# The logarithm and the exponential of the second layer on two chunks an instruction

## The chip, the cores and the metric

The kernel runs on one core of a Trainium2 chip. The metric is the device time of one execution in microseconds (us). Three runs of the kernel before took 3851.35, 3826.15 and 3860.42 us (median 3851.35). One more execution was profiled.

## The reference

The input holds 16 images of 64 channels and 256x256 pixels in float32. Two layers follow one another, each added to its own input:

```
x = x + sobel(gn(x))                    # layer 0
x = x + conv(gn(x))                     # layer 1
gn(v):    per group of two channels: (v - mean) / sqrt(var + 1e-5)
sobel(v): sqrt(gx*gx + gy*gy + 1e-8), two 3x3 filters on each channel
conv(v):  exp(E^T . log(relu(v) + 0.1)) + bias   # E is 64x64, over the channels
```

A mean and a variance over a whole image stand at the head of both layers. So nothing of layer 1 of an image can start before layer 0 of that image is complete.

## The kernel before, in words

An image lies in SBUF as 128 partitions (64 channels, upper and lower half) by 32 **chunks** of 1024 columns (four rows of 256 pixels). The kernel's `CH` is 32. The images are worked on one after the other, and each engine has its own program, ordered by semaphores that are waited for by count. A wait such as `final >= n*CH + k - 3` means that chunk k-4 of image n has been finished.

Each image has two phases. **Phase A** (layer 0) adds pairs of rows on GpSimd (line 243), boxes and differences on VectorE (lines 341 and 360), squares and roots on ScalarE (lines 500 to 514) and differences on TensorE (lines 593 to 603). It ends with the sums for the second normalization (`y_stats`, lines 405 to 420).

**Phase B** (layer 1) takes each chunk through five steps:

- GpSimd, `clamp` (line 250): clamps chunk k of the image into a work buffer `logs[k % 4]`. The wait for `mixed` keeps it from overwriting a buffer that TensorE has not read (chunk k-4).
- ScalarE, `log` (line 544): takes the logarithm in place, with a scale and a bias that are one value per partition each.
- TensorE, `mix_channels` (line 630): the 64x64 product, two matrix multiplications of 512 columns, into `psum[k % 4]`. In the trace a float32 multiplication shows as two instructions, so a chunk has four. It waits for `logged` of its chunk and for `final` of chunk k-4, whose PSUM buffer it reuses.
- ScalarE, `exp` (line 548): takes the exponential in place in PSUM.
- VectorE, `add_exp` (line 424): adds it onto the chunk of the image and raises `final`.

ScalarE's order before the change is log 0, log 1, exp 0, log 2, exp 1, and so on (lines 560 to 572). VectorE does more in phase B than `add_exp`: it takes the statistics of the next image's chunks (`chunk_stats`, line 294, two instructions a chunk). Three late chunks are done ahead of `add_exp` 0 (`FILL` is 4, and one more lies within `y_stats`), one each follows `add_exp` 0 to 5, none follows 6 to 9, and from chunk 10 on (`LAG` is 10) one each follows again, on chunks that have just been loaded. Behind chunk 30 the last two are done, the statistics are aggregated (`x_aggregate`, line 303), and `add_exp` 31 and the group means end the image. In the last image there is no next one, and no statistics are taken.

SyncE issues the transfers. `store` (line 171) waits for `final` of both chunks of a pair and writes 1 MB to memory. `replace` (lines 204 to 210) waits until the store of a pair has landed, loads the next image's pair into its place (line 154) and then issues the store two pairs on. Two stores are under way at most, and SyncE works through the pairs in order. In the last image only the stores are left.

Of the kernel before, what the change touches and what calls it, by code (L numbers as in the profile page):

```python
# [5 lines left out]
F32 = mybir.dt.float32  # L6
ALU = mybir.AluOpType
ACT = mybir.ActivationFunctionType

P = 128  # L10
ROWS = 4
# [7 lines left out]
def build(nc, x, exp_param, bias, eye, neg_eye, group_mean, out):  # L19
    W = 256  # L20
    N = ROWS * W
    IMAGES, PAIRS, _, _ = x.shape
    C = P // 2
    CH = 2 * PAIRS
# [17 lines left out]
    with ExitStack() as ctx:  # L42
        def sb(name, shape):
            return ctx.enter_context(nc.sbuf_tensor(name, shape, F32))

        def ps(name):
            return [ctx.enter_context(nc.psum_tensor(f"{name}{u}", [P, N], F32)) for u in range(4)]

        def sem(name):
            return ctx.enter_context(nc.semaphore(name))  # L50

        image = sb("image", [P, (HALF + 2) * W])
        pair_sum = sb("pair_sum", [P, 2, ROWS, W + 2])
        box = sb("box", [P, RING * ROWS, W + 1])
        work = [sb(f"work{i}", [P, N])[:] for i in range(2)]
        top_box = sb("top_box", [P, 1, W + 1])
        late = sb("late", [P, LATE * N])
        plus = sb("plus", [P, P])
# [3 lines left out]
        bias_sb = sb("bias_sb", [P, 1])  # L62
        eps_sobel = sb("eps_sobel", [P, 1])
# [5 lines left out]
        sx = sb("sx", [P, 4])  # L69
# [6 lines left out]
        log_var = sb("log_var", [P, 1])  # L76
        scale_y = sb("scale_y", [P, 1])
        log_bias = sb("log_bias", [P, 1])
        psum = ps("psum")

        p_buf = work
        top_pair = work[1][:, 0:W + 2].rearrange("p (r w) -> p r w", r=1)
        box_flat = box.rearrange("p r w -> p (r w)")
        pair_flat = pair_sum.rearrange("p u r w -> p u (r w)")
        logs = [work[0], work[1], pair_flat[:, 0, 0:N], pair_flat[:, 1, 0:N]]

        const_in = sem("const_in")
        const_set = sem("const_set")
# [21 lines left out]
        q_squared = sem("q_squared")  # L110
        summed = sem("summed")
        pe_summed = sem("pe_summed")
        rooted = sem("rooted")
# [5 lines left out]
        clamped = sem("clamped")  # L119
        logged = sem("logged")  # L120
        mixed = sem("mixed")
        exped = sem("exped")
        final = sem("final")
# [9 lines left out]
        def rows(k, n=N, ahead=0):  # L133

            return image[:, bass.ds(k * N + (1 + ahead) * W, n)]
# [153 lines left out]
        def _(dve):  # L289
            v = nc.vector  # L290
# [77 lines left out]

            def add_root(n, k, z):
                dve.wait_ge(rooted, n * CH + k + 1)  # L370
                v.scalar_tensor_tensor(out=rows(k), in0=psum[z][:], scalar=bias_sb[:, 0:1], in1=rows(k), op0=ALU.add,  # L371
                                       op1=ALU.add, accum_out=y_sum[:, bass.ds(k, 1)]).then_inc(y_ready, 1)

            def phase_a(n):
# [46 lines left out]

            def add_exp(n, k, z):
                dve.wait_ge(exped, n * CH + k + 1)
                v.tensor_tensor(rows(k), psum[z][:], rows(k), ALU.add).then_inc(final, 1)  # L424

            def phase_b(n, more):
                def late_stats(j):
# [14 lines left out]
                for k in range(LAG):  # L442
                    add_exp(n, k, k % 4)
                    if k + FILL < LAG:
                        late_stats(k + FILL)
# [7 lines left out]
                with dve.Fori(0, (CH - LAG - 2) // 4) as t:  # L453
                    for j in range(4):
                        add_exp(n, 4 * t + j + LAG, (j + LAG) % 4)
                        early_stats(4 * t + j, t, j // 2, j % 2)
                add_exp(n, CH - 2, (CH - 2) % 4)
                for k in range(CH - 2 - LAG, CH - LAG):
                    early_stats(k, k // 4, k // 2 % 2, k % 2)
# [20 lines left out]
        @block.scalar  # L480
        def _(act):
            a = nc.scalar

            def pad(n, first):

                act.wait_ge(x_stat, n * X_STATS + 4)
                a.copy(image[0:C, 0:W], gx[0:C, 0:1].broadcast_to([C, W])).then_inc(padded, 1)
                a.copy(image[C:P, (HALF + 1) * W:(HALF + 2) * W], gx[C:P, 0:1].broadcast_to([C, W])).then_inc(padded, 1)
                a.copy(top_pair[:, 0, 0:W + 2:W + 1], sx[:, 0:1].broadcast_to([P, 2])).then_inc(padded, 1)
                for u in range(2):  # L490
                    if not first:
                        act.wait_ge(mixed, n * CH - 1 + u)
                    a.copy(pair_flat[:, u, 0:ROWS * (W + 2)].rearrange("p (r w) -> p r w", w=W + 2)[:, :, 0:W + 2:W + 1],  # L493
                           sx[:, 0:1].broadcast_to([P, 2 * ROWS]).rearrange("p (r c) -> p r c", c=2)).then_inc(padded, 1)
                    if u == 0:
                        a.preload_act_table_set("sqrt_and_others")

            def square_p(n, k, u):
                act.wait_ge(p_ready, n * CH + k + 1)
                a.activation(p_buf[u], p_buf[u], ACT.Square)  # L500

            def square_q(n, k, z):
                act.wait_ge(q_ready, n * CH + k + 1)
                a.activation(psum[z][:], psum[z][:], ACT.Square).then_inc(q_squared, 1)  # L504

            def root(n, k, z):
                act.wait_ge(summed, n * CH + k + 1)
                act.wait_ge(pe_summed, n * CH + k + 1)
                a.activation(psum[z][:], psum[z][:], ACT.Sqrt, bias=eps_sobel[:, 0:1], scale=sx[:, 3:4]).then_inc(rooted, 1)  # L509

            def square_y(n, k, z):

                act.wait_ge(y_ready, n * CH + k + 1)
                a.activation(psum[z][:], rows(k), ACT.Square, bias=sx[:, 1:2],  # L514
                             accum_out=y_sq[:, bass.ds(k, 1)]).then_inc(y_squared, 1)

            def phase_a(n, first=False):
                pad(n, first)
                for k in range(4):
                    square_p(n, k, k % 2)  # L520
                    square_q(n, k, k)
                    if k == 1:
                        act.wait_ge(x_stat, n * X_STATS + X_STATS)
                    if k > 0:
                        root(n, k - 1, k - 1)
                    if k > 1:
                        square_y(n, k - 2, k - 2)

                def step(k, j):
                    square_p(n, k, j % 2)  # L530
                    square_q(n, k, j)
                    root(n, k - 1, (j + 3) % 4)
                    square_y(n, k - 2, (j + 2) % 4)

                with act.Fori(0, CH // 4 - 1) as t:
                    for j in range(4):
                        step(4 * t + 4 + j, j)
                root(n, CH - 1, 3)
                square_y(n, CH - 2, 2)
                square_y(n, CH - 1, 3)  # L540

            def log(n, k, u):
                act.wait_ge(clamped, n * CH + k + 1)
                a.activation(logs[u], logs[u], ACT.Ln, bias=log_bias[:, 0:1], scale=scale_y[:, 0:1]).then_inc(logged, 1)  # L544

            def exp(n, k, u):
                act.wait_ge(mixed, n * CH + k + 1)
                a.activation(psum[u][:], psum[u][:], ACT.Exp).then_inc(exped, 1)  # L548

            def phase_b(n):  # L550
                a.preload_act_table_set("natural_log_exp_and_others")

                act.wait_ge(y_stat, n * Y_STATS + Y_STATS)
                a.activation(log_var[:], sy[:, 2:3], ACT.Ln, bias=eps_gn[:, 0:1]).then_inc(y_scaled, 1)
                act.wait_ge(y_scaled, n * Y_SCALES + 1)
                a.activation(scale_y[:], log_var[:], ACT.Exp, scale=-0.5).then_inc(y_scaled, 1)
                act.wait_ge(y_scaled, n * Y_SCALES + 2)
                a.activation(log_bias[:], scale_y[:], ACT.Identity, bias=shift[:, 0:1], scale=sy[:, 5:6]).then_inc(y_scaled, 1)
                act.wait_ge(y_scaled, n * Y_SCALES + 3)
                log(n, 0, 0)  # L560
                log(n, 1, 1)
                exp(n, 0, 0)
                log(n, 2, 2)
                exp(n, 1, 1)
                log(n, 3, 3)
                exp(n, 2, 2)
                with act.Fori(0, CH // 4 - 1) as t:
                    for j in range(4):
                        k = 4 * t + 4 + j
                        log(n, k, j)  # L570
                        exp(n, k - 1, (j + 3) % 4)
                exp(n, CH - 1, 3)

            act.wait_ge(const_set, 3)
            phase_a(0, True)
            phase_b(0)
            with act.Fori(1, IMAGES) as n:
                phase_a(n)
                phase_b(n)
# [109 lines left out]
```

## Time and profile before

| | us |
|---|---|
| median of three runs | 3851.35 |
| profiled execution | 3843.19 |
| its span, first to last instruction | 3841.4 |
| VectorE (DVE) busy | 3574.1 (93%) |
| TensorE (PE) busy | 3480.9 (91%) |
| ScalarE (ACT) busy | 3321.1 (86%) |
| GpSimd (POOL) busy | 2132.4 (56%) |

Busy shares are averages over both phases. The granted TensorE clock was 0.978 of full speed over the span. In the rows below, PE is TensorE's multiplications, PEld its weight loads, DVE VectorE, ACT ScalarE, POOL GpSimd and SPq the queue of SyncE. In a timeline the columns are the start in us, the duration in us, engine, line, operation, output<-input and the count of merged instructions. The brackets give the engine's idle time just before, and whose end ended it.

### The profile page before, as it was taken

The numbers are of one execution on the slowest core, as the hardware profiler recorded it, in microseconds if no ns is written. First come the engines' busy times: TensorE is split into PE (matmuls) and PEld (weight loads), VectorE is DVE, ScalarE is ACT, GpSimd is POOL, SyncE is SP. The second block draws the span as 40 slices with busy tenths as digits, with TensorE's granted clock in tenths as the row PEclk, the third lists the DMA queues.
The fourth block names the chain that finished last, engine by engine and source line by source line (L and its number), as shares of the span: only waits on it lengthen the run. The fifth ranks groups of instructions, "written<-read, shape, count | busy, mean of one in ns | idle before, by whom it ended". The sixth has DMA issues, their size and how long they took to land.

```text
span 3841.4 us, 40590 instructions
## 1 busy us (share of the span) xinstructions
PE 3480.9 (91%) x7808; PEld 1404.5 (37%) x7808; DVE 3574.1 (93%) x4576; ACT 3321.1 (86%) x3745; POOL 2132.4 (56%) x1032
## 2 busy tenths in 40 slices
PE   4989989899898998989989799898998989899898
PEld 1424334243343433434334243343433334333343
DVE  8989999999999999999999899999999989899995
ACT  3988979899798997989979799798997979979798
POOL 3646556465564655547455465554645546455463
PEclk9999999999999999999999999999999999999999
DMA  5072270823608045090550905509064180632704
GB/s 222 0 294 111 110 296 1 322 82 145 261 12 355 38 187 218 12 372 21 204 202 23 361 21 200 205 23 382 0 238 167 59 347 0 256 149 79 283 0 175
DMA packets 87247, 618.01 MB, mean 161 GB/s; under 512 B 9664, under 2 KB 12096, under 8 KB 12096
## 3 DMA queue, kind: packets, MB, share of 16 engines
q1 hardware_dynamic: 87232, 617.88, 41.0%
q14 instruction: 14, 0.11, 0.0%
q8 instruction: 1, 0.02, 0.0%
HBM read 270.76 MB, written 268.44 MB: 140 GB/s over the span
## 4 chain that ended last, share of the span: by engine, by line
DVE 48%; issue 16%; DMA 16%; ACT 8%; PE 7%; DVEq 4%; SPq 1%; ACTq 0%
DVE box L341 14%; DVE image L371 12%; DMA out<-image 12%; DVE work L360 6%; DVE psum L366 6%; DMA image<-x 4%; DVE bn L294 4%; PE psum L630 4%; DVE image L424 3%; DVE work L356 1%; PE psum L620 1%; ACT work L544 1%; ACT psum L504 1%; ACT pair_sum L544 1%; ACT psum L548 1%
## 5 line engine op out<-in xcount | busy, mean ns | idle before, releaser
L243 POOL TENSOR_TENSOR pair_sum<-image 128x1024 f32 (+1 forms) x512 | 1561.4, 3050 | 998.8 <-DVE work L360 484.1
L593 PE MATMUL psum<-box,plus 128*128 128x512 f32 x2048 | 1098.8, 618 | 0.6 <-DVE box L341 0.6
L603 PE MATMUL psum<-box,minus 128*128 128x512 f32 x1792 | 915.4, 592 | 0.0
L424 DVE TENSOR_TENSOR image<-psum,image 128x1024 f32 (+1 forms) x512 | 618.3, 1210 | 103.4 <-ACT psum L548 103.4
L500 ACT ACTIVATE work<-work 128x1024 f32<-128x1024 f32 x512 | 540.9, 1057 | 190.7 <-DVE work L360 126.8
L371 DVE SCALAR_TENSOR_TENSOR image<-psum,bias_sb,image 128x1024 f32 (+1 forms) x512 | 651.4, 1272 | 21.2 <-ACT psum L509 21.2
L341 DVE TENSOR_TENSOR box<-pair_sum 128x1028 f32<-128x1028 f32 x512 | 623.1, 1217 | 7.4 <-ACT pair_sum L493 7.4
L360 DVE TENSOR_TENSOR work<-box 128x1024 f32<-128x1024 f32 x384 | 595.5, 1551 | 0.0
L509 ACT ACTIVATE psum<-psum,eps_sobel,sx 128x1024 f32<-128x1024 f32 x512 | 591.1, 1154 | 0.0
L548 ACT ACTIVATE psum<-psum 128x1024 f32<-128x1024 f32 x512 | 516.2, 1008 | 63.8 <-PE psum L630 46.7
L514 ACT ACTIVATE psum<-image,sx 128x1024 f32 (+1 forms) x512 | 566.5, 1107 | 3.1 <-DVE image L371 3.1
L630 PE MATMUL psum<-work,mix 128*128 128x512 f32 x1024 | 502.5, 616 | 67.4 <-ACT work L544 47.1
L593 PEld LDWEIGHTS psum<-box,plus 128*128 128x128 f32 x2048 | 348.1, 189 | 568.1 <-issue 526.3
L630 PE MATMUL psum<-pair_sum,mix 128*128 128x512 f32 x1024 | 506.8, 617 | 52.9 <-ACT pair_sum L544 31.0
L250 POOL TENSOR_SCALAR work<-image,sy 128x1024 f32<-128x1024 f32 x256 | 285.4, 1116 | 458.6 <-DVE sy L415 233.0
L613 PE MATMUL psum<-work,plus 128*128 128x512 f32 x1024 | 524.5, 594 | 5.3 <-ACT psum L504 5.3
L504 ACT ACTIVATE psum<-psum 128x1024 f32<-128x1024 f32 x512 | 515.2, 1006 | 15.9 <-PE psum L603 15.9
L294 DVE BATCH_NORM_STATS2 bn<-image (+1 forms) x724 | 458.8, 680 | 55.0 <-DMA image<-x 53.5
L603 PEld LDWEIGHTS psum<-box,minus 128*128 128x128 f32 x1792 | 339.8, 190 | 429.4 <-issue 429.4
L250 POOL TENSOR_SCALAR pair_sum<-image,sy 128x1024 f32<-128x1024 f32 x256 | 285.4, 1116 | 236.8 <-PE psum L630 236.8
L366 DVE TENSOR_TENSOR psum<-psum,work 128x512 f32<-128x512 f32 x512 | 352.5, 688 | 59.8 <-ACT psum L504 59.8
L630 PEld LDWEIGHTS psum<-work,mix 128*128 128x128 f32 x1024 | 174.7, 189 | 395.2 <-issue 296.1
(63 smaller groups left out, 2245.3 us busy)
## 6 DMA issues: line engine op xcount, KB each, us to landing
out<-image SPq DMA_DIRECT2D x256, 1024.0 KB, 9.0
image<-x SPq DMA_DIRECT2D x165, 1024.0 KB, 8.2
late<-x SPq DMA_DIRECT2D x30, 2048.0 KB, 9.8
image<-late SPq DMA_DIRECT2D x60, 1024.0 KB
image<-x SPq DMA_DIRECT2D x8, 2048.0 KB, 11.1
box<-x SPq DMA_DIRECT2D x15, 1024.0 KB, 4.8
image<-box SPq DMA_DIRECT2D x15, 1024.0 KB, 7.3
image<-x SPq DMA_DIRECT2D x32, 64.0 KB, 2.6
```

The costliest lines, as they stand in the source:

```text
L243: nc.gpsimd.tensor_tensor(pair_sum[:, u, :, 1:W + 1], rows3(k), rows3(k, ahead=1), ALU.add).then_inc(pairs_done, 1)
L250: nc.gpsimd.tensor_scalar(logs[k % LN_BUFS], image[:, k * N + W:(k + 1) * N + W], FLT_MAX, sy[:, 4:5], ALU.min, ALU.max).then_inc(clamped, 1)
L294: i = v.bn_stats(bn[:, bass.ds(k * (BN * STAT) + b * STAT, STAT)], tile[:, bass.ds(at + b * BANK, BANK)])
L341: v.tensor_tensor(box[:, r:r + ROWS], pair_sum[:, u, :, 0:W + 1], pair_sum[:, u, :, 1:W + 2], ALU.add).then_inc(box_done, 1)
L360: v.tensor_tensor(dst, box[:, r - 1:r + ROWS - 1, 1:W + 1], box[:, r:r + ROWS, 0:W], ALU.subtract).then_inc(p_ready, 1)
L366: v.tensor_tensor(psum[z][:, 0:BANK], psum[z][:, 0:BANK], p_buf[z % 2][:, 0:BANK], ALU.add).then_inc(summed, 1)
L371: v.scalar_tensor_tensor(out=rows(k), in0=psum[z][:], scalar=bias_sb[:, 0:1], in1=rows(k), op0=ALU.add, op1=ALU.add, accum_out=y_sum[:, ba ...
L424: v.tensor_tensor(rows(k), psum[z][:], rows(k), ALU.add).then_inc(final, 1)
L509: a.activation(psum[z][:], psum[z][:], ACT.Sqrt, bias=eps_sobel[:, 0:1], scale=sx[:, 3:4]).then_inc(rooted, 1)
L593: nc.tensor.matmul(dst, plus[:], box[:, r:r + BROWS, 1:W + 1], start=True, stop=False)
L603: i = nc.tensor.matmul(dst, minus[:], box[:, r - 1:r - 1 + BROWS, 0:W], start=False, stop=True)
L630: i = nc.tensor.matmul(psum[u][:, b * BANK:(b + 1) * BANK], mix[:], logs[u][:, b * BANK:(b + 1) * BANK], start=True, stop=True)
```

## The change

The four PSUM buffers become two tensors of 2048 columns, and `psum[z]` a half of one. The two work tensors become one of 2048 columns, and buffers 2 and 3 of `logs` move to the last 2048 columns of `pair_sum`, so that both pairs of buffers are contiguous. `log_two` and `exp_two` each work on a pair with one instruction and raise their semaphore by two at its end. The waits name the second chunk of the pair. The order on ScalarE becomes log 0, log 1, log 2+3, exp 0+1, log 4+5, exp 2+3, ..., log 30+31, exp 28+29, exp 30, exp 31. Nothing is changed on the other engines but the names of the PSUM halves.

```diff
         def ps(name):
-            return [ctx.enter_context(nc.psum_tensor(f"{name}{u}", [P, N], F32)) for u in range(4)]
+            return ctx.enter_context(nc.psum_tensor(name, [P, 2 * N], F32))
...
-        work = [sb(f"work{i}", [P, N])[:] for i in range(2)]
+        work_pair = sb("work_pair", [P, 2 * N])
+        work = [work_pair[:, i * N:(i + 1) * N] for i in range(2)]
...
-        psum = ps("psum")
+        psum_pair = [ps("psum0"), ps("psum1")]
+        psum = [psum_pair[z // 2][:, z % 2 * N:(z % 2 + 1) * N] for z in range(4)]
...
-        logs = [work[0], work[1], pair_flat[:, 0, 0:N], pair_flat[:, 1, 0:N]]
+        log_pair = [work_pair[:], pair_sum.rearrange("p u r w -> p (u r w)")[:, 2 * ROWS * (W + 2) - 2 * N:]]
+        logs = [log_pair[z // 2][:, z % 2 * N:(z % 2 + 1) * N] for z in range(4)]
...
             def exp(n, k, u):
                 act.wait_ge(mixed, n * CH + k + 1)
-                a.activation(psum[u][:], psum[u][:], ACT.Exp).then_inc(exped, 1)
+                a.activation(psum[u], psum[u], ACT.Exp).then_inc(exped, 1)
+
+            def log_two(n, k, h):
+                act.wait_ge(clamped, n * CH + k + 2)
+                a.activation(log_pair[h], log_pair[h], ACT.Ln, bias=log_bias[:, 0:1], scale=scale_y[:, 0:1]).then_inc(logged, 2)
+
+            def exp_two(n, k, h):
+                act.wait_ge(mixed, n * CH + k + 2)
+                a.activation(psum_pair[h][:], psum_pair[h][:], ACT.Exp).then_inc(exped, 2)
...
                 log(n, 0, 0)
                 log(n, 1, 1)
-                exp(n, 0, 0)
-                log(n, 2, 2)
-                exp(n, 1, 1)
-                log(n, 3, 3)
-                exp(n, 2, 2)
+                log_two(n, 2, 1)
+                exp_two(n, 0, 0)
                 with act.Fori(0, CH // 4 - 1) as t:
-                    for j in range(4):
-                        k = 4 * t + 4 + j
-                        log(n, k, j)
-                        exp(n, k - 1, (j + 3) % 4)
+                    for h in range(2):
+                        k = 4 * t + 4 + 2 * h
+                        log_two(n, k, h)
+                        exp_two(n, k - 2, 1 - h)
+                exp(n, CH - 2, 2)
                 exp(n, CH - 1, 3)
```

## Rows read from the trace of the kernel before

**Rows 1.** The page: busy time, share of the span and instructions by engine.
```profile
PE 3480.9 (91%) x7808; PEld 1404.5 (37%) x7808; DVE 3574.1 (93%) x4576; ACT 3321.1 (86%) x3745; POOL 2132.4 (56%) x1032
```

**Rows 2.** Stretches (phase B of two images): busy us (count), clock, DMA share, GB/s.
```profile
1854.00:1886.00 32.00, 27.76 (x60) 9.87 (x58) 26.78 (x43) 29.11 (x32) 16.68 (x15) 1.00 0.48 176
1886.00:1942.00 56.00, 40.06 (x82) 13.55 (x80) 50.36 (x67) 42.72 (x41) 23.68 (x19) 0.96 1.00 374
...
2607.00:2656.00 49.00, 39.60 (x81) 13.54 (x80) 49.00 (x65) 42.20 (x41) 23.64 (x19) 0.98 1.01 425
```

**Rows 3.** VectorE's waits, whole span: us in total, times, longest us.
```profile
DVE image L424 <- ACT psum L548: 103.4, 92, 5.4
...
DVE bn L294 <- DMA image<-x: 53.5, 35, 8.5
```

**Rows 4.** VectorE's waits from 0 to 60 us, the first loads.
```profile
DVE bn L294 <- DMA image<-x: 9.7, 3, 8.5
```

**Rows 5.** VectorE's waits in one phase B, 1852 to 1945 us.
```profile
DVE bn L294 <- DMA image<-x: 5.6, 5, 2.2
DVE image L424 <- ACT psum L548: 4.6, 4, 1.8
```

**Rows 6.** Groups by line of another phase B, 2575 to 2660 us: busy, mean, idle before.
```profile
L424 DVE TENSOR_TENSOR image<-psum,image 128x1024 f32 (+1 forms) x32 | 38.6, 1208 | 4.6 <-ACT psum L548 4.6
...
L294 DVE BATCH_NORM_STATS2 bn<-image (+1 forms) x44 | 28.0, 678 | 0.0
```

**Rows 7.** Timeline at the start of phase B, 1858 to 1867 us.
```profile
1858.62 3.65 DVE L294 BATCH_NORM_STATS2 bn<-late 128x6 f32<-128x512 f32 x6
...
1859.72 2.37 ACT L544 ACTIVATE work<-work,log_bias,scale_y 128x1024 f32<-128x1024 f32 x2
1859.76 2.21 POOL L250 TENSOR_SCALAR pair_sum<-image,sy 128x1024 f32<-128x1024 f32 x2
...
1861.01 3.70 PE L630 MATMUL psum<-work,mix 128*128 128x512 f32 x8 [1.24 <-ACT work L544]
...
1863.03 1.01 ACT L548 ACTIVATE psum<-psum 128x1024 f32<-128x1024 f32 x1 [0.94 <-PE psum L630]
...
1863.95 1.23 ACT L544 ACTIVATE pair_sum<-pair_sum,log_bias,scale_y 128x1024 f32<-128x1024 f32 x1
1864.07 1.23 DVE L424 TENSOR_TENSOR image<-psum,image 128x1024 f32<-128x1024 f32 x1 [1.80 <-ACT psum L548]
...
1866.40 1.21 DVE L424 TENSOR_TENSOR image<-psum,image 128x1024 f32<-128x1024 f32 x1
```

**Rows 8.** Timeline of `add_exp` 6 to 10 of the same phase, and of a store.
```profile
1877.99 2.34 DVE L424 TENSOR_TENSOR image<-psum,image 128x1024 f32<-128x1024 f32 x2
...
1880.67 0.34 SPq L171 DMA_DIRECT2D out<-image  x1
...
1881.18 1.22 DVE L424 TENSOR_TENSOR image<-psum,image 128x1024 f32<-128x1024 f32 x1 [0.86 <-ACT psum L548]
...
1883.25 1.23 DVE L424 TENSOR_TENSOR image<-psum,image 128x1024 f32<-128x1024 f32 x1 [0.84 <-ACT psum L548]
...
1885.61 1.23 DVE L424 TENSOR_TENSOR image<-psum,image 128x1024 f32 x1 [1.14 <-ACT psum L548]
```

**Rows 9.** Groups by line and shape on ScalarE: busy us, mean ns, idle before.
```profile
L548 ACT ACTIVATE psum<-psum 128x1024 f32<-128x1024 f32 x512 | 516.2, 1008 | 63.8 <-PE psum L630 46.7
...
L544 ACT ACTIVATE work<-work,log_bias,scale_y 128x1024 f32<-128x1024 f32 x256 | 313.0, 1228 | 0.5
...
L558 ACT ACTIVATE log_bias<-scale_y,shift,sy 128x1 f32<-128x1 f32 x16 | 6.2, 387 | 0.5
```

**Rows 10.** Timeline of the last image's phase B: its first logarithms, its end.
```profile
3764.77 2.37 ACT L544 ACTIVATE work<-work,log_bias,scale_y 128x1024 f32<-128x1024 f32 x2
...
3834.54 1.01 ACT L548 ACTIVATE psum<-psum 128x1024 f32<-128x1024 f32 x1 [1.06 <-PE psum L630]
3835.58 1.23 DVE L424 TENSOR_TENSOR image<-psum,image 128x1024 f32<-128x1024 f32 x1 [0.84 <-ACT psum L548]
```

More of the change, by code:

```diff
@@ L370, in add_root @@
                 dve.wait_ge(rooted, n * CH + k + 1)
-                v.scalar_tensor_tensor(out=rows(k), in0=psum[z][:], scalar=bias_sb[:, 0:1], in1=rows(k), op0=ALU.add,
+                v.scalar_tensor_tensor(out=rows(k), in0=psum[z], scalar=bias_sb[:, 0:1], in1=rows(k), op0=ALU.add,
                                        op1=ALU.add, accum_out=y_sum[:, bass.ds(k, 1)]).then_inc(y_ready, 1)
@@ L423, in add_exp @@
                 dve.wait_ge(exped, n * CH + k + 1)
-                v.tensor_tensor(rows(k), psum[z][:], rows(k), ALU.add).then_inc(final, 1)
+                v.tensor_tensor(rows(k), psum[z], rows(k), ALU.add).then_inc(final, 1)
             def phase_b(n, more):
@@ L503, in square_q @@
                 act.wait_ge(q_ready, n * CH + k + 1)
-                a.activation(psum[z][:], psum[z][:], ACT.Square).then_inc(q_squared, 1)
+                a.activation(psum[z], psum[z], ACT.Square).then_inc(q_squared, 1)
             def root(n, k, z):
@@ L508, in root @@
                 act.wait_ge(pe_summed, n * CH + k + 1)
-                a.activation(psum[z][:], psum[z][:], ACT.Sqrt, bias=eps_sobel[:, 0:1], scale=sx[:, 3:4]).then_inc(rooted, 1)
+                a.activation(psum[z], psum[z], ACT.Sqrt, bias=eps_sobel[:, 0:1], scale=sx[:, 3:4]).then_inc(rooted, 1)
             def square_y(n, k, z):
                 act.wait_ge(y_ready, n * CH + k + 1)
-                a.activation(psum[z][:], rows(k), ACT.Square, bias=sx[:, 1:2],
+                a.activation(psum[z], rows(k), ACT.Square, bias=sx[:, 1:2],
                              accum_out=y_sq[:, bass.ds(k, 1)]).then_inc(y_squared, 1)
```

## The prediction, made blind

> **What bounds the kernel now.** I read the busy shares first: VectorE is busy 93% of the span and ScalarE 86% [rows 1]. These mix two phases, and the change touches phase B alone, so phase B's stretches come next. In the first 32 us of one such phase ScalarE is busy 29.1 us and VectorE 26.8; in the 56 us that follow VectorE has 50.4 and ScalarE only 42.7 [rows 2]. So ScalarE leads at the start and has slack afterwards. The DMA share says what else is short: 0.48 in the first stretch, 1.00 in the second, also in the other image, where 425 GB/s instead of 374 are moved [rows 2].
>
> VectorE's waits put numbers on this. One phase B has 4.6 us of waiting for the exponential, four times, and 5.6 us for loads [rows 5]; another has the same 4.6 us and none for loads [rows 6]. Over the run the exponential costs VectorE 103.4 us [rows 3]. Fifteen times 4.6 is 69, and the other 34 us fall in the last image, where no statistics fill VectorE's time. Loads cost 53.5 us [rows 3], 9.7 of them at the very start [rows 4]: 43.8 us over 15 images, unevenly spread.
>
> The timeline shows where the 4.6 us sit: 1.80 us ahead of `add_exp` 0 [rows 7], then 0.86, 0.84 and 1.14 ahead of 8, 9 and 10 [rows 8], the stretch in which VectorE has no statistics to take. From chunk 10 on it never waits for ScalarE. So for 15 images ScalarE matters in its **latency at the start**; only in the last does its rate matter.
>
> **The change part by part.** *Price of a wide instruction.* The trace has none. A logarithm of 1024 columns takes 1.228 us, an instruction of the same engine with the same two operands per partition takes 0.387 us on one column, and an exponential 1.008 us [rows 9]. The slope is (1.228 - 0.387)/1023 = 0.822 ns a column, or 0.84 us for 1024. I take 1.23 + 0.84 = 2.07 us for `log_two` and 1.01 + 0.84 = 1.85 for `exp_two`. The upper bound is two single ones each, 2.46 and 2.02 (nothing saved); the lower one is what the slope alone gives, 1.68 each. The slope row is the nearest, being of the same kind. Saved is 0.39 + 0.17 = 0.55 us a pair. From one start to the next a logarithm takes 1.14 us (2.37 - 1.23) and an exponential 0.92 (1863.03 to 1863.95) [rows 7]; with 0.84 added, 1.98 and 1.76.
>
> The Trainium skill, "VectorE: DVE Perf Modes", section on the trn2 errata, gives ScalarE a fixed cost of 224 cycles from SBUF and 172 from PSUM, at 1.2 GHz. That would be an estimated 0.19 + 0.14 = 0.33 us saved a pair and 1.89 us for `log_two`. Row and page differ for the logarithm; by the page the total below would fall by about 1 us, since only the last image's loop would be shorter.
>
> *Start of an image, 15 times.* T = 0 is the start of log 0, 1859.72 [rows 7]. Before, exp 0 starts at 3.31 and `add_exp` 0 at 4.35. After: log 0, log 1 at 1.14, and log 2+3 at 2.28 (clamp 3 is done at 2.25), to 4.35. TensorE's eight instructions of chunks 0 and 1 run from 1.29 to 4.99 as now [rows 7]: a first chunk takes 2.0 us, a second 1.7 more. Exp 0+1 needs both, so it runs from 5.01 to 6.86, and `add_exp` 0 starts at 6.88: **2.53 us later**. VectorE's three late chunks of statistics (3.65 us [rows 7]) end at 2.55 and cover none of it.
>
> *Chunks 2 to 10.* VectorE then goes on in steps of 2.32 us (1864.07 to 1866.40 [rows 7]) while each chunk has its statistics. Exp 2+3: ScalarE is free at 5.01 + 1.76 + 1.98 = 8.75, so done at 10.6, wanted at 11.5. Exp 4+5: log 4+5 ends at 8.84, TensorE adds 3.7, done at 14.5, wanted at 16.2. Exp 6+7: TensorE's chunk 7 waits for `add_exp` 3 (ends 15.0), done at 18.95, wanted at 20.8. Exp 8+9: chunk 9 waits for `add_exp` 5 (ends 19.7), so TensorE ends at 21.75 and the pair at 23.6. VectorE, without statistics here, wants it at 23.05 and waits 0.6. Exp 10+11: chunk 10 waits for `add_exp` 6 (ends 22.0), plus 3.7 and 1.85 makes 27.6; VectorE is free at 26.0 and waits 1.65. `add_exp` 10 starts at about 27.8; now it starts at 25.89 [rows 8]. So of the 2.53 us, 0.6 are won back where VectorE waits today: **+1.9 us an image**. With the upper prices it is +2.1.
>
> *Rest of those images.* A pair on VectorE takes 4.64 us. ScalarE's pair takes 1.98 + 1.76 = 3.74. Through TensorE the loop from log to exp to the next log in the same buffers is 2.07 + 0.13 + 3.7 + 1.76 = 7.7 us for four chunks, under VectorE's 9.28. From `add_exp` k-3, which frees the PSUM half, the pair's exponential is ready 2.05 + 1.85 = 3.9 us later, or 5.9 behind a running `log_two`; it is wanted after three steps, 6.95. So what is saved on ScalarE here costs and gives nothing: VectorE or the transfers cover it. GpSimd's clamps (1.1 us each [rows 7]) wait for TensorE as now, and their buffer loop (1.1 + 2.07 + 3.7, about 7 us) fits as well.
>
> *Stores and loads.* SyncE queues each pair's load behind the landing of its store. The store of chunks 6 and 7 is issued at 1880.67 [rows 8], when `add_exp` 7 has ended at T = 20.6; after, that is 23.1, so +2.5, and the next (chunk 9) 24.8 to 26.0, +1.2. Where loads are late, the end of the image follows this chain. Between 0 (the wait absorbs it) and +2.5 I take 2.2 for the images that wait for loads, 12 of the 15 (the view of [rows 5] taken of each; the other three are as [rows 6]), nearer to the first store since the DMA engines are full from there on [rows 2].
>
> *Last image.* Its step is the latency loop: log 1.23, to TensorE 0.13, 2.0 there, exp 0.92, so 4.29 us for two chunks. From log 0 to exp 31 are 3834.54 - 3764.77 = 69.8 us [rows 10]. After, four chunks take 7.7 us instead of 8.6: exp 0+1 at 5.0, exp 28+29 at 5.0 + 14 x 3.85 = 58.9, log 30+31 having ended there; TensorE needs 0.13 + 3.7 for both chunks, so exp 31 starts at 62.8. **-7.0 us**; with the upper prices (8.25 us a loop) -3.
>
> *Sum.* 3 x 1.9 + 12 x 2.2 - 7.0 = +25 us. Against the profiled execution, 3843.2, that is 3868. This execution lies 8 us under the median of the three runs and within their spread, so I predict in the middle, 3872.
>
> **The rivals.** *A: the load wait absorbs the delay.* In images that wait for loads VectorE comes 1.9 us later and waits less, if the transfers are held by bytes and not by their first store. For it: the DMA share of 1.00; against: the transfers start from stores that come later. Then 12 images cost some 0.3 us, 3 cost 1.9, and the last wins 7: 3845, no change.
>
> *B, faster: ScalarE's time counts throughout.* 15 pairs x 0.55 us x 16 images = 132 us, so 3711. Against it stands VectorE, which from chunk 10 on never waits for ScalarE. It would take hold only if VectorE or the transfers sped up too, which nothing in the rows does. By the Trainium skill, "Perfetto Trace Analysis", section on Scalar/DVE operations, larger operations help where the engine is saturated; 42.7 of 56 us is not that.
>
> *C, slower: the pair misses its slot in the steady part.* The ring from `add_exp` k-3 to exp has 6.95 us and needs 5.9. From 1.05 us more on (a wide instruction that costs more than two single ones, or a later semaphore), each pair makes VectorE wait. At 0.2 us over, 10 pairs x 15 images x 0.2 = 30 us on top of the 25, near 3898.
>
> **How the numbers follow.** Chances: forecast 0.62, A 0.18, C 0.14, B 0.06. About 1% (38 us) is what a measurement of this kernel can tell from no change. Faster by more is B, with a little spread of the runs on A: 0.07. Slower by more is most of C (0.11) and the upper end of the forecast (0.06): 0.17. The rest is 0.76. The range goes from A's end, 3843, to C's, 3900; the bounds of the prices lie inside (2.5 us in all 15 images and -3 in the last give 3843 + 35 = 3878).
>
> **What would show it.** Right: in phase B VectorE's wait for the exponential grows from 4.6 to about 6.6 us in each of 15 images, some 4.3 ahead of `add_exp` 0; `log_two` near 2.07 and `exp_two` near 1.85 us; ScalarE's busy time down by some 130 us with nothing of it in the span; the last image's phase shorter by 7 us. Wrong: waits for the exponential behind chunk 12 (C), load waits that shrink by as much as the start grows (A), or a first `add_exp` that isn't later.

## The result and the profile after

The changed kernel takes 3867.51 us (median of 20 runs, 3844.95 to 3887.86), the kernel before 3838.31 (20 runs, 3800.87 to 3860.42). The ratio is **1.0078, 95% interval 1.0055 to 1.0100**: 30 us slower, between 21 and 38. The profiled execution has a span of 3848.9 us.

The page's line on the engines, which answers to [rows 1], and two of VectorE's waits over the whole span, which answer to [rows 3] (us in total, times, longest):

```profile
PE 3457.1 (90%) x7808; PEld 1414.3 (37%) x7808; DVE 3569.9 (93%) x4576; ACT 3232.1 (84%) x3265; POOL 2132.3 (55%) x1032
```
```profile
DVE image L427 <- ACT psum L559: 132.0, 60, 8.0
...
DVE bn L297 <- DMA image<-x: 38.3, 26, 8.1
```

ScalarE is busy 89 us less and VectorE as long as before, yet VectorE waits 132.0 us for the exponential instead of 103.4. Load waits came out lower in this one execution (38.3 after 53.5, with 9.7 at the very start in both). It lies 17 us under its kernel's median (3850.74 us), that of the kernel before 5 above (3843.19), so the two can't stand for the load waits of the two kernels; those vary from execution to execution, as the experiments show.

ScalarE's groups by shape, which answer to [rows 9], give the price of a wide instruction:

```profile
L559 ACT ACTIVATE psum<-psum 128x2048 f32<-128x2048 f32 x240 | 447.0, 1863 | 128.4 <-PE psum L639 123.7
L555 ACT ACTIVATE pair_sum<-pair_sum,log_bias,scale_y 128x2048 f32<-128x2048 f32 x128 | 266.8, 2085 | 0.0
```

A pair of exponentials takes 1.863 us (two single ones 2.016), a pair of logarithms 2.085 (2.456). So 0.52 us are saved a pair. Single instructions overlap by about 0.09 us where one follows the other (two logarithms of 1.228 us show as 2.37), which is why the busy time falls by 89 us and not by 240 x 0.52 = 125.

The start of one phase B, on ScalarE, answers to [rows 7 and 8] (start, duration, engine, line, operation, idle before):

```profile
2592.43 2.37 ACT L547 ACTIVATE work_pair<-work_pair,log_bias,scale_y 128x1024 f32<-128x1024 f32 x2
2594.78 2.09 ACT L555 ACTIVATE pair_sum<-pair_sum,log_bias,scale_y 128x2048 f32<-128x2048 f32 x1
2597.52 1.86 ACT L559 ACTIVATE psum<-psum 128x2048 f32<-128x2048 f32 x1 [0.65 <-PE psum L639]
2599.30 2.08 ACT L555 ACTIVATE work_pair<-work_pair,log_bias,scale_y 128x2048 f32<-128x2048 f32 x1
```

and VectorE in the same phase, its `add_exp` 0, 6, 8 and 10:

```profile
2599.41 1.23 DVE L427 TENSOR_TENSOR image<-psum,image 128x1024 f32<-128x1024 f32 x1 [4.43 <-ACT psum L559]
...
2613.33 2.34 DVE L427 TENSOR_TENSOR image<-psum,image 128x1024 f32<-128x1024 f32 x2
2616.25 2.36 DVE L427 TENSOR_TENSOR image<-psum,image 128x1024 f32<-128x1024 f32 x2 [0.58 <-ACT psum L559]
2620.42 1.23 DVE L427 TENSOR_TENSOR image<-psum,image 128x1024 f32 x1 [1.81 <-ACT psum L559]
```

Counted from log 0 (T = 0 at 2592.43), exp 0+1 starts at 5.09 and `add_exp` 0 at 6.98, where it stood at 4.35. `add_exp` 10 is at 27.99, where it stood at 25.89. VectorE waits 4.43 + 0.58 + 1.81 = 6.8 us here instead of 4.6, and the same 6.8 in each of the 15 images with statistics.

The last image answers to [rows 10]: its log 0 and its last exponential.

```profile
3777.93 2.37 ACT L547 ACTIVATE work_pair<-work_pair,log_bias,scale_y 128x1024 f32<-128x1024 f32 x2
...
3841.20 1.01 ACT L551 ACTIVATE psum<-psum 128x1024 f32<-128x1024 f32 x1 [0.71 <-PE psum L639]
```

From the one to the other are 63.27 us, before 69.77: 6.5 us gained up to exp 31.

### The profile page after: what moved, and what is told of

It reads as the page before. It is cut to its first block, busy times and chain, and to the rows that moved or that the text cites. A ratio compares the mean times of both kernels' runs of the same rounds, so it can differ in the third digit from the quotient of the medians.

```text
span 3848.9 us, 40366 instructions
## 1 busy us (share of the span) xinstructions
PE 3457.1 (90%) x7808; PEld 1414.3 (37%) x7808; DVE 3569.9 (93%) x4576; ACT 3232.1 (84%) x3265; POOL 2132.3 (55%) x1032
## 4 chain that ended last, share of the span: by engine, by line
DVE 54%; issue 15%; DMA 12%; PE 6%; ACT 6%; DVEq 5%; SPq 1%; POOL 0%; ACTq 0%
DVE box L344 14%; DVE image L374 12%; DMA out<-image 9%; DVE bn L297 6%; DVE work_pair L363 6%; DVE image L427 6%; DVE psum L369 6%; DMA image<-x 3%; PE psum L639 3%; DVE work_pair L359 1%; PE psum L629 1%; ACT psum L507 1%; ACT psum L559 1%; DVEq L337 1%; ACT work_pair L503 1%
## 5 line engine op out<-in xcount | busy, mean ns | idle before, releaser
L427 DVE TENSOR_TENSOR image<-psum,image 128x1024 f32 (+1 forms) x512 | 615.9, 1211 | 132.0 <-ACT psum L559 132.0
L503 ACT ACTIVATE work_pair<-work_pair 128x1024 f32<-128x1024 f32 x512 | 540.9, 1057 | 190.7 <-DVE work_pair L363 126.8
L363 DVE TENSOR_TENSOR work_pair<-box 128x1024 f32<-128x1024 f32 x384 | 595.6, 1551 | 0.0
L639 PE MATMUL psum<-work_pair,mix 128*128 128x512 f32 x1024 | 496.3, 616 | 88.7 <-DVE image L427 55.1
L559 ACT ACTIVATE psum<-psum 128x2048 f32<-128x2048 f32 x240 | 447.0, 1863 | 128.4 <-PE psum L639 123.7
L639 PE MATMUL psum<-pair_sum,mix 128*128 128x512 f32 x1024 | 493.5, 613 | 62.5 <-DVE image L427 55.0
L253 POOL TENSOR_SCALAR work_pair<-image,sy 128x1024 f32<-128x1024 f32 x256 | 285.5, 1116 | 473.1 <-PE psum L639 240.1
L622 PE MATMUL psum<-work_pair,plus 128*128 128x512 f32 x1024 | 524.5, 594 | 5.3 <-ACT psum L507 5.3
L507 ACT ACTIVATE psum<-psum 128x1024 f32<-128x1024 f32 x512 | 515.2, 1006 | 14.5 <-PE psum L612 14.5
L297 DVE BATCH_NORM_STATS2 bn<-image (+1 forms) x724 | 459.1, 681 | 39.4 <-DMA image<-x 38.3
L369 DVE TENSOR_TENSOR psum<-psum,work_pair 128x512 f32<-128x512 f32 x512 | 352.8, 689 | 58.4 <-ACT psum L507 58.4
L639 PEld LDWEIGHTS psum<-work_pair,mix 128*128 128x128 f32 x1024 | 178.5, 190 | 405.3 <-DVE image L427 228.7
```

What stands on the lines that cost most here:

```text
L297: i = v.bn_stats(bn[:, bass.ds(k * (BN * STAT) + b * STAT, STAT)], tile[:, bass.ds(at + b * BANK, BANK)])
L363: v.tensor_tensor(dst, box[:, r - 1:r + ROWS - 1, 1:W + 1], box[:, r:r + ROWS, 0:W], ALU.subtract).then_inc(p_ready, 1)
L369: v.tensor_tensor(psum[z][:, 0:BANK], psum[z][:, 0:BANK], p_buf[z % 2][:, 0:BANK], ALU.add).then_inc(summed, 1)
L427: v.tensor_tensor(rows(k), psum[z], rows(k), ALU.add).then_inc(final, 1)
L639: i = nc.tensor.matmul(psum[u][:, b * BANK:(b + 1) * BANK], mix[:], logs[u][:, b * BANK:(b + 1) * BANK], start=True, stop=True)
```

## The experiments

The theory on trial: ScalarE's rate doesn't matter in 15 of the 16 images, its latency up to chunk 10 does. The wide exponential makes VectorE 2.1 us later there, and the last image gives 6.5 us back. The rivals: load waits absorb the delay; the new buffers or the wide instructions cost time elsewhere. Ratios are against the kernel before, run on the same chip in the same comparison. Its median lay at 3838, 3846, 3833 and 3835 us in the four comparisons (the changed kernel's, the first four experiments', the short stores', the last two), so a ratio from one comparison can't be set against one of another to better than 0.003. The last two experiments ran on another chip than the short stores they are set against; with short stores each kernel's 4 to 7 runs lie within 1 to 5 us.

### Pairs in the last image alone, and in the first 15 alone

```diff
-            def phase_b(n):
+            def phase_b(n, pairs):
...
             phase_a(0, True)
-            phase_b(0)
-            with act.Fori(1, IMAGES) as n:
+            phase_b(0, False)
+            with act.Fori(1, IMAGES - 1) as n:
                 phase_a(n)
-                phase_b(n)
+                phase_b(n, False)
+            phase_a(IMAGES - 1)
+            phase_b(IMAGES - 1, True)
```

Here `pairs` chooses between the order after and the order before; the contiguous buffers stay in both. The complement has True, True and False in these three places.

> Pairs in the last image alone; images 1 to 15 have single instructions in the old order, but the new contiguous buffers. If the cost is the late start of the first exponential in 15 images (my theory): that cost is gone and the last image's 6.5 us gain stays, so about 6.5 us under the kernel before, ratio 0.998. If the new buffer layout itself costs the time (rival): some 25 us over the kernel before, ratio 1.006 or more. Trace: VectorE's wait for the exponential 4.6 us in each of the first 15 phases B, about 63.3 us from log 0 to exp 31 in the last.

Measured: 3828.67 us, ratio **0.9963 (0.9942 to 0.9984)**. VectorE waits 4.6 us in each of the first 15 phases B. In the last one, log 0 to exp 31 are 63.28 us:

```profile
3762.43 2.37 ACT L547 ACTIVATE work_pair<-work_pair,log_bias,scale_y 128x1024 f32<-128x1024 f32 x2
...
3825.71 1.01 ACT L551 ACTIVATE psum<-psum 128x1024 f32<-128x1024 f32 x1 [0.71 <-PE psum L656]
```

The layout of the buffers costs nothing, and this version is faster than the kernel before. The 14 us are more than the 6.5 that the change of work explains, though 6.5 lies at the edge of the interval (6 to 22 us); a later run takes this up.

> The complement: pairs in images 1 to 15, single instructions in the last. My theory: 15 x 2.1 = 32 us and no gain at the end, ratio 1.008 (with the store chain up to 15 x 2.5 = 38, 1.010), above the changed kernel's by 6.5 us. If load waits absorb the delay in most images: 3 x 2.1 + 12 x 0.3, some 10 us, ratio 1.003. Trace: 6.8 us wait for the exponential in 15 phases B, 69.8 us from log 0 to exp 31 in the last.

Measured: 3869.27 us, ratio **1.0057 (1.0033 to 1.0081)**, so 13 to 31 us. VectorE waits 6.8 us in 15 phases, and log 0 to exp 31 take 69.77 us in the last. The trace is as the theory says. The time, 22 us, lies about midway between the theories (32 and 10); 32 lies at the interval's upper end, and 10 us just below its lower one. The 6.5 us above the changed kernel did not show either: the two medians, of different comparisons, are 2 us apart. The kernel before ran high in this one (3846).

### More statistics ahead of the first `add_exp`

```diff
-    FILL = 4
+    FILL = 6
```

> The changed kernel, but VectorE takes five late chunks of statistics ahead of add_exp 0 instead of three (FILL 6 for 4; the same work in another order). My theory, that the cost is latency ahead of add_exp 0 with VectorE idle: add_exp 0 still starts at T = 7.0, but the wait ahead of it falls from 4.4 to about 2.0 us, chunks 4 to 9 then run at ScalarE's pace (3.8 us a pair), exp 10+11 starts at T = 24.0 and add_exp 10 at about 26.0, where the kernel before has it (25.9). So about 6 us under the kernel before, ratio 0.998. If the wide instructions hold up VectorE in the steady part instead (rival): no change against the changed kernel, 1.007.

Measured: 3897.00 us, ratio **1.0128 (1.0101 to 1.0155)**. My expectation failed by some 55 us. First VectorE's start, TensorE's chunk 7 and VectorE's `add_exp` 10, then VectorE's waits over the span:

```profile
2143.63 6.02 DVE L297 BATCH_NORM_STATS2 bn<-late 128x6 f32<-128x512 f32 x10
2151.71 1.23 DVE L427 TENSOR_TENSOR image<-psum,image 128x1024 f32<-128x1024 f32 x1 [2.06 <-ACT psum L559]
...
2159.94 1.98 PE L639 MATMUL psum<-pair_sum,mix 128*128 128x512 f32 x4 [0.33 <-DVE image L427]
...
2171.84 1.22 DVE L427 TENSOR_TENSOR image<-psum,image 128x1024 f32 x1 [1.54 <-ACT psum L559]
```
```profile
DVE image L427 <- ACT psum L559: 117.7, 75, 8.0
DVE bn L297 <- DMA image<-x: 86.9, 60, 8.6
```

The wait ahead of `add_exp` 0 fell to 2.06 us, as expected. But `add_exp` 10 comes at T = 27.1 (log 0 is at 2144.72), not 26.0: four of the first `add_exp` still carry statistics, and they free the PSUM halves too late for the exponentials to run at ScalarE's pace (TensorE's chunk 7 waits for `add_exp` 3). That gives back 0.9 us of the 2.1, not all. And the load waits more than doubled, to 86.9 - 9.7 = 77 us. Where the loads are late, VectorE's path isn't what one measures, hence the kernels with short stores.

### The same kernels with short stores

```diff
-                sp.dma_start(out[bass.ds(n, 1), bass.ds(pair, 1)].rearrange("b q p f -> (b q p) f"),
-                             image[:, bass.ds(pair * (2 * N) + W, 2 * N)]).then_inc(chunk_out[v], 16)
+                sp.dma_start(out[bass.ds(n, 1), bass.ds(pair, 1), :, 0:N // 2].rearrange("b q p f -> (b q p) f"),
+                             image[:, bass.ds(pair * (2 * N) + W, N // 2)]).then_inc(chunk_out[v], 16)
```

> The kernel before with every store cut to the first 512 of its 2048 columns (three quarters of the output are not written), so that the loads behind the stores land early. The load waits of phase B (43.8 us in the profiled execution) vanish, the 4.6 us wait for the exponential stays. Both theories: some 40 to 48 us under the kernel before, about 3800, with little spread from run to run. This is the base for the next three.

Measured: 3792.93 us (3792.54 to 3795.26). The load waits are gone but for the first loads, and with them the spread of the runs, from tens of us to 3:

```profile
DVE image L424 <- ACT psum L548: 103.5, 92, 5.4
...
DVE bn L294 <- DMA image<-x: 9.7, 3, 8.3
```

> The changed kernel with the same short stores. My theory, that the cost is VectorE's path: 15 x 2.1 - 6.5 = 25 us above the kernel before with short stores. If the measured 29 us came from loads that start later (rival): no more than a few us above it, or even 6.5 under it.

Measured: 3815.76 us (3811.70 to 3816.69), **22.8 us above** the kernel before with short stores. So the cost stands without any load wait, near the 25 expected; how near is in part chance, as the table below shows. Its waits:

```profile
DVE image L427 <- ACT psum L559: 132.0, 60, 8.0
...
DVE bn L297 <- DMA image<-x: 9.8, 3, 8.3
```

> The kernel with five late chunks ahead of add_exp 0 (FILL 6), short stores. In its trace with full stores add_exp 10 comes 0.8 us earlier than in the changed kernel, but load waits were 78 us. If those load waits made it slow (my theory now): 12 us under the changed kernel with short stores, 13 above the kernel before with short stores. If VectorE's path itself is longer (rival): 25 us or more above the changed kernel with short stores, as with full stores.

Measured: 3810.85 us, 4.9 under the changed kernel and 17.9 above the kernel before, both with short stores. With full stores the load waits were what made it slow, not VectorE's path; but the gain is 4.9 and not 12 us. In the steady images phase B is 0.9 us shorter than the changed kernel's, and the following phase A 0.9 us longer (the last section).

### Logarithms in pairs, exponentials single

```diff
-                exp_two(n, 0, 0)
+                exp(n, 0, 0)
+                exp(n, 1, 1)
...
                         log_two(n, k, h)
-                        exp_two(n, k - 2, 1 - h)
+                        exp(n, k - 2, 2 - 2 * h)
+                        exp(n, k - 1, 3 - 2 * h)
```

> Logarithms in pairs, exponentials single (log 0, log 1, log 2+3, exp 0, exp 1, log 4+5, exp 2, exp 3, ...). My theory: exp 0 starts at T = 4.3 behind log 2+3 and add_exp 0 at 5.3 (before 4.35, changed kernel 7.0); ScalarE then needs 3.8 us a pair, so exp 10 starts at 23.3 and add_exp 10 at about 24.5 (before 25.9): 1.4 us an image saved, and 7.6 in the last image: 29 us under the kernel before, ratio 0.993. If the pair granularity of the logarithm costs as much as that of the exponential (rival): 1.003 or more.

Measured: 3834.97 us, ratio **0.9986 (0.9965 to 1.0007)**, some 5 us and not 29 (-13 to +3). Its trace is nearly as expected; VectorE's `add_exp` 0 and 10, with log 0 at 1155.50:

```profile
1160.89 1.23 DVE L427 TENSOR_TENSOR image<-psum,image 128x1024 f32<-128x1024 f32 x1 [2.83 <-ACT psum L551]
...
1180.30 1.22 DVE L427 TENSOR_TENSOR image<-psum,image 128x1024 f32 x1 [0.89 <-ACT psum L551]
```

That is T = 5.4 and 24.8, 1.1 us earlier at chunk 10 than before (expected 1.4). Of the 2.63 us by which the changed kernel's `add_exp` 0 is later, 1.03 are here too, since log 2+3 stands ahead of exp 0; they are made up for by chunk 10. With short stores the gain should be there in full.

> Logarithms in pairs, exponentials single, short stores. My theory: add_exp 10 at T = 24.8 instead of 25.9 and the last image 7.7 us shorter, so 15 x 1.1 + 7.7 = 24 us under the kernel before with short stores; with full stores most of that had been given back as load waits. If wide logarithms bring less than that on VectorE's path (rival): as with full stores, 5 us under it.

Measured: 3768.53 us, **24.4 under** the kernel before with short stores, as expected (24). With full stores the interval leaves 3 us lost to 13 gained. Where the rest goes is not shown: load waits are what full stores add, but the execution profiled with full stores lies 19 us under the median (3816.29), and its load waits are 48.5 us over the span, no more than the 53.5 of the kernel before.

### Exponentials in pairs, logarithms single, with short stores

```diff
-                log(n, 0, 0)
-                log(n, 1, 1)
-                log_two(n, 2, 1)
+                for k in range(4):
+                    log(n, k, k)
                 exp_two(n, 0, 0)
...
-                        log_two(n, k, h)
+                        log(n, k, 2 * h)
+                        log(n, k + 1, 2 * h + 1)
                         exp_two(n, k - 2, 1 - h)
```

> The other half alone: exponentials in pairs, logarithms single, stores cut to 512 columns as before (three quarters of the output are not written). Base: the kernel before with short stores, 3792.9 us. My theory, that the pair of exponentials makes the late start: exp 0+1 at T = 5.1 and add_exp 10 at T = 28.0 as in the changed kernel, 2.1 us later in 15 images; the last image gains 5.6 instead of 6.5 us. So 23 to 26 us above the base, about 3817. If the pair of logarithms makes it (rival): within a few us of the base, or under it.

Measured: 3821.89 us, **29.0 above** the kernel before with short stores (expected 23 to 26). VectorE waits 6.8 to 7.1 us a phase; in one with log 0 at 2568.09, `add_exp` 0 comes at T = 7.1:

```profile
2575.17 1.23 DVE L427 TENSOR_TENSOR image<-psum,image 128x1024 f32<-128x1024 f32 x1 [4.52 <-ACT psum L559]
```

The last image gains 4.9 us up to exp 31 and not 5.6. So the pair of exponentials makes the cost. The two halves don't add up: the pair of logarithms, which alone gains 24 us, takes only 6 back beside paired exponentials (29.0 against 22.8).

> Pairs in the last image alone, stores cut to 512 columns. My theory: 6.5 us under the kernel before with short stores (3792.9), so 3786.4. If part of the 14 us that the same kernel gained with full stores is real work saved (rival): 14 us under it, about 3779.

Measured: 3787.39 us, 5.5 under the kernel before with short stores. The last image's gain is 6.5 us up to exp 31, and some 0.7 less to the end of the program. The rest of the 14 measured with full stores is no work saved; it lies in load waits or in the width of that interval.

The traces with short stores tell where each difference lies. Stretches added up, in us against the kernel before with short stores:

| | 15 phases B | last image from log 0 to the end | phases A and the time before the first log 0 | profiled span |
|---|---|---|---|---|
| changed | +31.4 | -5.8 | -2.4 | +23.2 |
| FILL 6 | +18.3 | -5.8 | +5.5 | +18.0 |
| logarithm pairs | -16.5 | -7.7 | +0.7 | -23.6 |
| exponential pairs | +32.9 | -3.5 | -0.4 | +29.1 |
| last image alone | 0.0 | -5.8 | 0.0 | -5.8 |

The first column is the theory's: 15 times 2.1 for the changed kernel. The third is in no theory here; for the changed kernel its -2.4 are -4.6 in the phases A and +2.2 before the first log 0. So where a time agrees with a path to better than some 5 us, that is chance.

What the full stores add to each kernel, the difference of its two medians: before 3838.3 - 3792.9 = 45 us (40 to 53 with its other medians), changed 52, pairs in the last image 41, logarithm pairs 66, FILL 6 86. So VectorE's path and the loads add up to the time, but not independently: full stores cost the logarithm pairs and FILL 6 more than the kernel before, and pairs in the last image alone no more.

## Why the prediction was right

**The price of the wide instruction** was taken from a slope between one column and 1024: 2.07 and 1.85 us, measured 2.085 and 1.863. The fixed cost in the Trainium skill, "VectorE: DVE Perf Modes", section on the trn2 errata, would give an estimated 1.89 us for the logarithm; the row of 2.085 decides against it.

**The start:** `add_exp` 0 was to come 2.53 us later, it comes 2.63 later. The reason holds too: exp 0+1 waits for TensorE's second chunk and runs on for a second one, with nothing left on VectorE to cover it. The missing 0.1 is the time from TensorE's end to the exponential's start, 0.10 us (2597.42 to 2597.52) where I had 0.02. That it is the exponential is shown by the halves tried alone (24.4 us faster with paired logarithms, 29.0 slower with paired exponentials).

**Chunks 2 to 10:** the waits of 0.6 and 1.65 us were measured as 0.58 and 1.81; +1.9 us an image was predicted and +2.1 is in the trace. (My own steps end at 26.0 + 1.65 = 27.65, which would be +1.76; the 27.8 came from the difference of the waits.) The later start and the slightly longer instructions, carried along, are the difference.

**The rest of the images:** no wait for the exponential behind chunk 10 in any of the 15 phases, so rival C, the missed slot, did not come. VectorE's busy time is unchanged, and 89 us less on ScalarE gave nothing back there: rival B is out. The drop in busy time on the profile's page, 89 us, is smaller than the 130 us I named, since I summed durations that overlap.

**Stores and loads:** I added 0.3 us for 12 images, 4 us, on top of VectorE's path. The later store is there: that of chunks 6 and 7 is issued at T = 23.6, where it stood at 20.95 (2.6 later, predicted 2.5).

```profile
2616.01 0.34 SPq L174 DMA_DIRECT2D out<-image  x1
```

What it costs isn't shown: 29.2 us (full stores) against 22.8 (short) are some 6 us, with the spread of the runs no more than a sign. Rival A, that load waits absorb the delay, would have left 2 us in all; the interval starts at 21. (The run with short stores has no loads to wait for and can't speak on A.) The sign that I had named for A, load waits that shrink, does show in the two profiled executions, by 15 us, but the changed kernel's lies 17 us under its median. The kernel with pairs in images 1 to 15, the same work there, was profiled at its median of 3869.27 us, with load waits near the 53.5 of the kernel before:

```profile
DVE bn L297 <- DMA image<-x: 50.6, 32, 8.4
```

**The last image:** -7.0 predicted, -6.5 in the trace up to exp 31. The loop from log to TensorE to exp to the next log takes 7.78 us for four chunks and not 7.7; fourteen half loops of 0.04 us more each make the half microsecond.

```profile
3798.58 1.86 ACT L559 ACTIVATE psum<-psum 128x2048 f32<-128x2048 f32 x1 [0.15 <-PE psum L639]
3800.36 2.08 ACT L555 ACTIVATE work_pair<-work_pair,log_bias,scale_y 128x2048 f32<-128x2048 f32 x1
...
3802.57 3.69 PE L639 MATMUL psum<-work_pair,mix 128*128 128x512 f32 x8 [0.32 <-ACT work_pair L555]
...
3806.36 1.86 ACT L559 ACTIVATE psum<-psum 128x2048 f32<-128x2048 f32 x1 [0.15 <-PE psum L639]
```

From exponential to exponential are 7.78 us. The added time is again that from TensorE's end to the exponential. GpSimd's clamp (3798.58 to 3799.70) ends 0.66 us before `log_two` starts and does not hold it up. Behind exp 31 the prediction had nothing; 0.7 us of the gain are lost there (the table), so the last image gives 5.8.

**The sum:** +25 us predicted, 29.2 between the medians. The median of the kernel before lay at 3838 in the larger sample, 13 us under the three runs that I had. So the base that I added to, 3847, was 9 us too high and the sum 4 too low, and that the 3872 predicted came to lie only 4 us above the measured 3867.5 is in part luck. The term of 0.3 us for 12 images is in no trace; the traces show 15 x 2.1 - 5.8 = 26 us of path, and the rest of the 29.2 lies within the interval of 21 to 38.

## What to carry to other kernels

Merging instructions on an engine that isn't the bound saves its time and sells latency: ask first how long the consumer goes without input at the head of each phase, and how many buffers one instruction then holds. Merge the producer's side (here the logarithm) and leave single the instruction whose result the bounding engine waits for, or merge only where the rate counts (here the last image). With full stores the gain of the first of these was within the noise; pairs that begin only behind chunk 10, where the changed kernel never waited, were not tried. And where transfers are nearly as long as the work, take them away in an experiment before reading a small change of the path: here that cut the spread of the runs from between 14 and 60 us to between 1 and 5.

## What the runs showed of the hardware that I had not expected

The transfers run at different rates from image to image of one execution with the DMA engines full. Two stretches of the changed kernel (busy us of the engines with counts, clock, DMA share, GB/s):

```profile
2620.00:2669.00 49.00, 37.48 (x77) 12.84 (x75) 48.58 (x63) 36.91 (x21) 22.52 (x18) 0.98 1.01 426
1904.00:1962.00 58.00, 38.17 (x77) 13.50 (x75) 50.67 (x65) 36.56 (x20) 22.56 (x18) 0.93 0.98 366
```

At 426 GB/s VectorE never waits for loads, at 366 it waits 6.8 us in the phase, with the same work and the same start. It isn't only that the longer stretch holds idle time: over the same first 32 us (2620 to 2652 and 1904 to 1936) the rates are 426 and 362. With FILL 6, 13 of 15 images had such waits; why that order of work draws the lower rate stays open.

Phase A isn't of one length either. From `x_aggregate` to the next log 0 it takes between 157.5 and 158.9 us, from image to image and kernel to kernel. With short stores it settles, in the changed kernel and with FILL 6, on two different lengths, and in the kernel before it alternates between 157.5 and 158.4. In steady images it lasts 157.55 us (changed kernel, 2409.76 to 2567.31) or 158.42 (FILL 6, 2403.78 to 2562.20) in these two. They part at one wait of VectorE near its start, the changed kernel first, then FILL 6:

```profile
2420.62 0.70 DVE L369 TENSOR_TENSOR psum<-psum,work_pair 128x512 f32<-128x512 f32 x1 [1.58 <-ACT psum L507]
```
```profile
2415.50 0.70 DVE L369 TENSOR_TENSOR psum<-psum,work_pair 128x512 f32<-128x512 f32 x1 [2.44 <-ACT psum L507]
```

The difference is 0.86 us, which is the 0.9 that the shorter phase B had won. What makes the longer of the two waits was not tried.
